# Chunked cross-attention: V's split halves kept contiguous, and spread over the padded tile by DMAs in 64-byte runs

### Which function is being tuned?

```python
def proj(t, W, b):
    t = t.transpose(0, 2, 1) @ W.T + b
    return t.reshape(N, nc, CHUNK, H, Dh)
qh, kh, vh = proj(q, Wq, bq), proj(k, Wk, bk), proj(v, Wv, bv)
scores = einsum('bnqhd,bnkhd->bnhqk', qh, kh) / sqrt(Dh)
scores = scores + where(km > 0, 0.0, NEG)          # mask over keys
attn = softmax(scores, axis=-1)
out = einsum('bnhqk,bnkhd->bnqhd', attn, vh).reshape(N, T, C)
out = (out @ W_out.T + b_out).transpose(0, 2, 1) * masks + x
return (out - mean(out, 2)) * rsqrt(var(out, 2) + 1e-5)
```

### Which lines change?

`v_dense` becomes (half of the tokens, group, part, channel), so that ScalarE and VectorE each write runs of 128 contiguous f16 elements. `v_sb` becomes (chunk, group, part, 256 places), and a set of weights is 128 contiguous elements. The DMAs move the same bytes to the corresponding places: 64 KB each, four for half a unit, as before. What a DMA moves in one piece was 128 elements of two bytes (256 bytes: 32 channels by group and part) and is now the 32 channels of one head, group and part (64 bytes).

```diff
-        v_dense = [sb(f"v_dense{i}", [P, 2, P, G, 2], F16) for i in range(2)]
-        v_sb = [sb(f"v_sb{i}", [P, CU, 2 * P, 2 * G], F16) for i in range(2)]
+        v_dense = [sb(f"v_dense{i}", [P, 2, G, 2, P], F16) for i in range(2)]
+        v_sb = [sb(f"v_sb{i}", [P, CU, G, 2, 2 * P], F16) for i in range(2)]
...
-            return v_dense[half][:, :, :, :, part].rearrange("p a x g -> p a g x")
+            return v_dense[half][:, :, :, part, :]
...
+                            cols = slice(DH * slot, DH * slot + DH)
                             src = v_dense[half][64 * ab:64 * ab + 64, :, :, :, :] \
-                                .rearrange("p a (l y) g s -> p (a l) (y g s)", l=2)[:, :, P * slot:P * slot + P]
+                                .rearrange("p a g s (l y) -> p (a g s l) y", l=2)[:, :, cols]
                             first = v_place(4 * half + ab)
-                            dst = v_sb[v % 2][64 * slot:64 * slot + 64, first:first + 2, :, :] \
-                                .rearrange("p c (l y) s -> p (c l) (y s)", l=2)[:, :, P * slot:P * slot + P]
+                            dst = v_sb[v % 2][64 * slot:64 * slot + 64, first:first + 2, :, :, :] \
+                                .rearrange("p c g s (l y) -> p (c g s l) y", l=2)[:, :, cols]
                             sp.dma_start(dst, src).then_inc(v_spread[half], 16)
...
-                                    ins = nc.tensor.matmul(dst, v_sb[v % 2][:, v_place(chunk), 64 * low:64 * low + P, 2 * g + part],
+                                    ins = nc.tensor.matmul(dst, v_sb[v % 2][:, v_place(chunk), g, part, 64 * low:64 * low + P],
```

More of the change, by code:

```diff
@@ L569, in zero @@
                 dve.memset(q_sb[i][:, :, :, :, :].bitcast(F32), 0.0).then_inc(q_zeroed, 1)
-                dve.memset(v_sb[i][:, :, :, :].bitcast(F32), 0.0).then_inc(v_zeroed, 1)
+                dve.memset(v_sb[i][:, :, :, :, :].bitcast(F32), 0.0).then_inc(v_zeroed, 1)
             zero(0)
```

### What did one profiled run look like?

How to read it: one execution, slowest core, us unless ns; L and a number is a source line. 1 busy time by engine, 2 the same in 40 slices (tenths; PEclk the granted TensorE clock), 3 DMA queues, 4 the chain that set the end, 5 groups by cost and what they waited for, 6 DMA issues and landing times.

```text
span 1360.0 us, 37482 instructions
## 1 busy us (share of the span) xinstructions
PE 1307.9 (96%) x14360; PEld 1110.3 (82%) x14360; DVE 1181.4 (87%) x1965; ACT 1090.9 (80%) x1674; POOL 988.2 (73%) x907
## 2 busy tenths in 40 slices
PE   5899999999999999999999999999999999999984
PEld 4788888888888888888888888888888888888873
DVE  5789889989998998988898888988988899988992
ACT  3677887978879787887978878897887988788772
POOL 3477777777777777777777777777777777777763
PEclk9999999999999999999999999999999999999997
DMA  3345554554645555554654645555554654655452
GB/s 100 101 120 116 133 168 113 152 153 126 183 110 170 139 133 144 147 159 110 167 139 123 181 114 165 135 139 143 148 156 113 184 126 119 177 125 164 109 149 78
DMA packets 245010, 188.09 MB, mean 138 GB/s; under 512 B 153696, under 2 KB 187488, under 8 KB 244832
## 3 DMA queue, kind: packets, MB, share of 16 engines
q1 hardware_dynamic: 244832, 185.69, 51.4%
HBM read 84.94 MB, written 33.55 MB: 87 GB/s over the span
## 4 chain that ended last, share of the span: by engine, by line
PE 71%; ACT 9%; POOL 5%; issue 4%; SPq 4%; DMA 4%; DVE 3%; ACTq 0%; POOLq 0%; DVEq 0%
PE qk_bank L697 21%; PE o_bank L788 11%; PE vy_bank L767 10%; PE vy_bank L697 9%; PE s_bank L722 9%; PE t_bank L736 6%; PE s_bank L713 3%; DMA mask<-in_mask_Bx1x_ff_dram 3%; SPq L344 2%; ACT q_sb L539 2%; POOL ctx_lo L443 1%; POOL z_sb L453 1%; SPq L370 1%; ACT ctx_hi L469 1%; ACT pt_hi L556 1%
## 5 line engine op out<-in xcount | busy, mean ns | idle before, releaser
L453 POOL TENSOR_TENSOR z_sb<-y_sb,x_sb 128x512 f32<-128x512 f32 x128 | 165.8, 1295 | 166.6 <-DVE y_sb L616 166.6
L411 POOL TENSOR_TENSOR probs<-probs,row_inv 128x512 f32<-128x512 f32 x256 | 269.1, 1051 | 4.2 <-DVE row_inv L638 4.1
L443 POOL TENSOR_TENSOR ctx_lo<-ctx_raw,ctx_hi 128x512 fp32r<-128x512 f32 x128 | 163.2, 1298 | 135.9 <-ACT ctx_hi L469 135.9
L788 PEld LDWEIGHTS o_bank<-pt_hi,v_sb 128*128 128x128 f16 x4096 | 217.2, 118 | 44.3 <-issue 33.2
L788 PE MATMUL o_bank<-pt_hi,v_sb 128*128 128x64 f16 x4096 | 244.7, 199 | 4.5 <-DVE pt_lo L631 3.3
L539 ACT ACTIVATE q_sb<-qk_bank,q_bias 64x512 f16<-64x512 f32 x256 | 175.0, 684 | 87.2 <-PE qk_bank L697 82.3
L602 DVE SCALAR_TENSOR_TENSOR q_sb<-qk_bank,q_bias,q_sb 64x512 f16<-64x512 f32 x256 | 192.0, 750 | 50.9 <-ACT q_sb L539 49.0
L518 ACT ACTIVATE probs<-probs 128x512 f32<-128x512 f32 x256 | 166.8, 652 | 83.6 <-DVE probs L625 82.3
L788 PE MATMUL o_bank<-pt_lo,v_sb 128*128 128x64 f16 x2048 | 230.4, 198 | 0.0
L722 PEld LDWEIGHTS s_bank<-k_sb,q_sb 128*128 128x128 f16 x3072 | 193.3, 98 | 30.2
L722 PE MATMUL s_bank<-k_sb,q_sb 128*128 128x128 f16 x3072 | 213.2, 219 | 0.0
(11 more groups left out here) (68 smaller groups left out, 2837.4 us busy)
## 6 DMA issues: line engine op xcount, KB each, us to landing
ctx_raw<-in_ctx_dram SPq DMA_DIRECT2D x64, 512.0 KB, 4.7
k_sb<-k_dense SPq DMA_DIRECT2D x512, 64.0 KB, 2.1
v_sb<-v_dense SPq DMA_DIRECT2D x512, 64.0 KB, 3.7
x_sb<-in_x_dram SPq DMA_DIRECT2D x64, 512.0 KB, 6.0
mask<-in_mask_Bx1x_ff_dram SPq DMA_DIRECT2D x64, 256.0 KB, 5.1
out_dram<-w_rows SPq DMA_DIRECT2D x64, 256.0 KB, 5.0
out_dram<-w_t SPq DMA_DIRECT2D x48, 256.0 KB, 2.9
out_dram<-out_sb SPq DMA_DIRECT2D x16, 256.0 KB, 4.2
```

The lines of the kernel that those rows point to most:

```text
L411: pool.tensor_tensor(p3, p3, inv, ALU.mult).then_inc(normed, 1)
L443: pool.tensor_tensor(ctx_lo[v % 2][:, ci, :], ctx_raw[v % 2][:, ci, :], ctx_hi[v % 2][:, ci, :].bitcast(F32), ALU.subtract).then_inc(ctx_l ...
L453: pool.tensor_tensor(z_sb[:, v % UB, g, :], y_sb[y % 2][:, :], x_sb[v % 2][:, g, :], ALU.add) \
L788: ins = nc.tensor.matmul(dst, v_sb[v % 2][:, v_place(chunk), 64 * low:64 * low + P, 2 * g + part], pt[r % 2][:, pcol:pcol + CHUNK], start= ...
```

### How fast was the old version?

| | before |
|---|---|
| time, median of 3 | 1357.98 us (1353.35 to 1359.64) |
| profiled execution | 1361.91 us, span 1360.0 us |
| TensorE matmul (PE) busy | 1307.9 us, 96% |
| TensorE weight load (PEld) busy | 1110.3 us, 82% |
| VectorE (DVE) busy | 1181.4 us, 87% |
| ScalarE (ACT) busy | 1090.9 us, 80% |
| GpSimd (POOL) busy | 988.2 us, 73% |
| DMA queue of the kernel | 244832 packets, 185.69 MB, 51.4% of 16 engines' span |
| DMA packets under 512 B | 153696 |
| granted TensorE clock | 0.992 |
| spread of V, one DMA of 64 KB | 3.7 us from issue to landing, x512 |

### Faster or slower?

Slower: a run takes 3.1% more time than it did.

The changed kernel takes 1399.82 us (median; 1396.91 to 1402.63), the kernel before 1358.32 us in the same comparison: a ratio of 1.031 (95% interval 1.029 to 1.033), 3.1% slower. The forecast was faster, 1335 us.

The account below looks back on a forecast made before the run. The prediction took TensorE, busy 96%, to bound the kernel. From 1358 us it took 20 to 25 for shorter products and fewer waits, with the queue just keeping up, giving 1335 us, range 1305 to 1430.

Parts of the forecast that it names:

- V has four steps of slack; the queue should just keep up.: DMA queue: V's packets rise from 131072 to 524288, the queue from 51.4% to 85%; mask and K behind have less slack.
- The price of a 64-byte packet: DMA engines: 20.7 ns per 64-byte packet, on a line through 50.6 (1 KB) and 26.7 (256 bytes); V spreads 3500 to 10850 us.
- strongest case for slower: DMA queue: a 64-byte packet costs no less than 26.7 ns, queue needs 99.7%, mask and K late, about 1420 us; slower overall 0.33.
- The gain of 20 to 25 us: Whole kernel: sum of shorter products with V and fewer waits of TensorE, taken from 1358 us to give 1335.
- 10 from the products with V: TensorE: products at about 31 ns instead of 34.6, about 20 us over 6144 or maybe nothing; counted as 10 us.
- 10 to 15 from shorter passes of ScalarE and VectorE: ScalarE's V copy 0.70 us shorter, 128 times, VectorE's subtract about as much; mostly off the path, 10 to 15 us of TensorE waits.

### Why was the prediction wrong?

**The main cause.** The change is 41.5 us slower because SyncE is held while it issues V's DMAs, and what it issues after them, the mask, comes too late for TensorE. Each V DMA has 1024 packets instead of 256. In one stretch the first two of four were issued in 0.64 and 0.68 us and the third in 3.56. The mask, behind them in the same order, goes out some 3 us later there, and TensorE waits for it 52.5 us in all where it waited 5.5. Loading the mask one unit earlier, with the 64-byte runs and the slow issues left as they are, took the kernel from 1399.8 to 1348.4 us. The same move gave 9.2 us to the kernel with the new layout and 256-byte runs. So of the 64 us that the 64-byte runs cost (1399.8 less the 1335.6 of a kernel with the new layout and 256-byte runs, which puts heads in wrong places and is a measure only), about 42 go with the late mask. The other 22 are what the 64-byte runs still cost once the mask is early. The clock is part of the loss: between its start and its end the changed kernel has seven stretches at 1.2 GHz, each behind a wait for the mask of 1.9 to 3.95 us and 27 us together, where the kernel before has none. Some 26 us of them were matmuls, so about 13 us were lost beside the waiting, an estimate from that trace. The fall of the mean clock, from 0.992 to 0.977, would give more; most of the rest is a stretch of 20 us within the first 35, ahead of the first such wait.

**"V has four steps of slack; the queue should just keep up."** This step failed. The prediction allowed for V's added packets by the busy time of the DMA engines and by the four steps between V's place in the order and its use, and had no term for the issuing of them. The DMA engines did keep up: 85% had been forecast, 62.2% was measured. The issuer did not: SyncE's slack, its waiting for GpSimd, fell from 353 to 110 us. The slack of V was looked at; the slack that mattered was that of the loads that share V's place in the order.

**The price of a 64-byte packet**, forecast at 20.7 ns, was too high. By the packets' own records it was 10.3 ns in the mean, and 19.3 ns for the 256-byte packets before (26.7 forecast), so that V's spreads rose from 2536 to 5424 us of the engines' time, where 3500 to 10850 had been forecast. The shares of the queue say nearly the same: (0.622 x 1395.1 less 0.514 x 1360.0) x 16 = 2700 us more. The prediction's strongest case for slower, that a 64-byte packet costs as much as a 256-byte one and fills the queue to 99.7%, is wrong in its cause, though it named the mask that lands late; that its 1420 us come near the measured time is luck. The Trainium skill, DMA: Bandwidth & Descriptors, section Why small descriptors are slow (HBM only), states that transfers from SBUF to SBUF don't suffer the penalty of small descriptors. This trace agrees only in part: the queue was far from full (62.2%), but the same bytes of V took the engines 2.1 times as long.

**The gain of 20 to 25 us**, 10 from the products with V and 10 to 15 from shorter passes of ScalarE and VectorE, was right in its sum by luck and wrong in its parts. With the new layout and 256-byte runs the kernel took 1335.6 us, 22.6 less. But the 24 products of a step went from 0.83 to 0.71 us, 0.12 x 256 = 31 us, where 10 had been counted, and TensorE's busy time fell by as much (1307.9 to 1276.4). ScalarE and VectorE, 0.75 and 0.70 us shorter on each of 128 passes, gave nothing that shows: TensorE was idle 58.4 us where it had been 52.1, with waits a little longer (16.4 for 12.0 us on VectorE's low part of Q, 7.5 for 5.5 on the mask).

**What wasn't settled.** Why the third DMA is held isn't seen. While it was held, the DMA engines went from busy to idle, as the windows of the changed kernel show (last columns granted clock, DMA share, GB/s):

```profile
605.00:606.00 1.00, 1.00 (x12) 0.60 (x11) 0.99 (x2) 0.97 (x2) 0.04 (x1) 1.00 1.19 241
606.00:607.00 1.00, 1.00 (x14) 0.96 (x12) 0.97 (x3) 1.00 (x3) 1.00 (x1) 1.00 0.70 90
607.00:608.00 1.00, 1.00 (x6) 0.82 (x5) 1.00 (x3) 0.72 (x2) 1.00 (x2) 1.00 0.07 5
608.00:609.00 1.00, 1.00 (x10) 0.96 (x9) 1.00 (x4) 0.99 (x3) 1.00 (x2) 1.00 0.30 28
```

The hold ends at 607.98, after a microsecond with the engines at 0.07. That looks as if the third could be handed over only once most of the earlier ones was done; in the whole trace, when the issue of a third ended, 500 or fewer of the 2048 packets ahead of it were still under way in 116 of 125 cases. But no run took it apart, and the number of packets alone doesn't explain it: with six DMAs in a row the fifth and the sixth weren't held, though some 2000 packets were ahead of each. Of the 22 us that remain with the early mask, the two profiled executions show 16.3 (1340.9 and 1324.6 us), and 13 of these can be read from the waits (9.4 us of TensorE at the bank that V shares with the output projection, and 3.7 more for Q's low part); the rest stays open. So does why the layout gave 13.9 us beside 64-byte runs and 22.6 beside 256-byte ones. Issuing two of V's four DMAs a step later took 1591 us, since SyncE's steps aren't apart in time: six DMAs came in a row, and ScalarE waited 273 us for V's buffer.

### What carries over to other kernels?

Price a DMA with many short runs twice: by the time of its packets on the DMA engines, and by the time that the issuing engine is held, and then ask what stands behind it in that engine's order and how late that may be. If a layout is worth its short runs, first bring the loads with little slack ahead of them; with that, the layout and its 64-byte runs took 1348 us, under the 1358 of before. Steps in the program are no distance in time: an engine that waits at two places in four steps issues all between them in one go.

### What did the runs show of the hardware?

- The issue of a DMA from SyncE cost the same for 64 packets (K's spread, about 0.65 us) and 256 (V before, 0.66 us for each of four in 2.65 us), and for the first two of 1024 (0.64 and 0.68 us); the third was held 3.56 us. In the next half the first three took 0.65, 1.25 and 3.82 us. Over the whole trace the third took over 1 us in 123 of 125 cases, 2.59 us in the mean, and the others 0.72 to 0.79. The Trainium skill, DMA: Bandwidth & Descriptors, section Issuing engines are not separate DMA queues, calls the time on the sequencer to initiate a DMA usually small relative to the DMA itself. For the held DMA it wasn't: 3.56 us, where a V DMA took 4.2 from issue to landing in the median.
- Weights of 128 f16 elements with a step of four loaded in 118 ns, contiguous in 98, and the matmuls of 64 columns on them followed at 29.6 ns instead of 34.6 (0.71 and 0.83 us by 24), though the page counts loads as overlapping matmuls.
- After TensorE's wait of 3.95 us the granted clock was 1.2 GHz (0.50) for over five microseconds of work, and full again after that. The windows of the changed kernel (first columns length and PE busy, last ones clock, DMA share, GB/s):

```profile
616.00:617.00 1.00, 0.00 (x0) 0.00 (x0) 0.00 (x0) 0.55 (x2) 0.00 (x0) 1.00 0.57 164
617.00:618.00 1.00, 0.00 (x0) 0.00 (x0) 0.00 (x0) 0.00 (x0) 0.00 (x0) 0.94 1.00 352
618.00:619.00 1.00, 0.00 (x0) 0.00 (x0) 0.44 (x2) 0.00 (x0) 0.00 (x0) 0.50 1.06 389
...
623.00:624.00 1.00, 1.00 (x4) 0.76 (x3) 0.88 (x2) 0.00 (x0) 1.00 (x2) 0.50 0.79 168
624.00:625.00 1.00, 1.00 (x7) 0.90 (x6) 0.00 (x0) 0.44 (x1) 1.00 (x2) 0.65 0.94 358
625.00:626.00 1.00, 1.00 (x13) 0.96 (x12) 0.00 (x0) 1.00 (x3) 0.65 (x2) 1.00 0.69 194
```

A wait of under 4 us thus cost TensorE's next 5 us half of their speed as well. Few waits did so: TensorE waited for the mask 37 times, and seven stretches at 1.2 GHz follow, the one behind 3.95 us being the longest.

- Passes of 128x512 from PSUM into f16 took ScalarE 1351 and VectorE 1343 ns with a step of four elements in `v_dense`, and 604 and 644 ns with contiguous ones. VectorE's pass also reads the high part at that step, so its share of writing isn't taken apart.
